# Packing the first transfers of an eight-core vision tower in DRAM, and splitting one of them

**Profiler page.** One profiled execution on the slowest core, in us unless ns is written; L12 is line 12 of the kernel. 1 busy time (PEld: TensorE's weight loads), 2 busy tenths in 40 slices (PEclk: granted clock), 3 DMA queues, 4 the chain that ended last, 5 costly groups with the idle time before them and its releaser, 6 DMA issues.

```text
span 61.3 us, 1251 instructions; the slowest of 8 cores (59.9 to 61.3 us)
## 1 busy us (share of the span) xinstructions
PE 53.5 (87%) x480; PEld 47.2 (77%) x480; DVE 27.3 (45%) x97; ACT 22.7 (37%) x64; POOL 12.7 (21%) x37
## 2 busy tenths in 40 slices
PE   4999359898999799999999999999999999999400
PEld 3786339588896677879868869999999999999300
DVE  1000004949969624156979753689511511000650
ACT  2600000457479453337919233902610110132900
POOL 6920007639408960000004000300000000000000
PEclk9999999999999999999999999999999999999999
DMA  0799999998999999899951000000000000000001
GB/s 0 219 236 220 257 296 320 312 315 298 245 326 305 396 353 337 300 342 332 348 215 49 0 0 0 0 0 11 0 0 0 0 0 0 0 11 0 0 0 54
DMA packets 2550, 9.34 MB, mean 152 GB/s; under 512 B 452, under 2 KB 880, under 8 KB 1776
## 3 DMA queue, kind: packets, MB, share of 16 engines
q1 hardware_dynamic: 2480, 9.19, 48.1%
q10 hardware_dynamic: 64, 0.06, 0.3%
HBM read 9.17 MB, written 0.08 MB: 151 GB/s over the span
## 4 chain that ended last, share of the span: by engine, by line
PE 64%; DVE 14%; DMA 12%; ACT 2%; issue 2%; SPq 1%; DVEq 0%; ACTq 0%
PE psum L612 20%; DMA embed_sb<-in_embed 12%; PE psum L310 8%; PE psum L579 5%; PE psum L301 4%; PE psum L553 3%; PE psum L466 3%; PE psum L319 3%; PE psum L408 2%; DVE prod L838 2%; DVE psum L840 2%; PE psum L326 2%; PE psum L341 2%; PE psum L363 2%; SPq L267 1%
## 5 line engine op out<-in xcount | busy, mean ns | idle before, releaser
L612 PE MATMUL psum<-wide,w_sb 128*128 128x128 f32 (+1 forms) x112 | 14.6, 270 | 0.0
L612 PEld LDWEIGHTS psum<-wide,w_sb 128*128 128x128 f32 x112 | 14.0, 192 | 0.0
L301 PE MATMUL psum<-still 128*128 128x256 bf16 x50 | 8.2, 311 | 0.9 <-POOL still L1045 0.9
L301 PEld LDWEIGHTS psum<-still 128*128 128x128 bf16 x50 | 5.5, 115 | 2.0 <-POOL still L1045 0.9
L579 PE MATMUL psum<-wo_sb,wide 128*76 128x128 f32 x32 | 5.9, 274 | 0.0
L341 PE MATMUL psum<-embed_sb 128*76 128x128 f32 x24 | 3.2, 278 | 1.9 <-DMA embed_sb<-in_embed 1.9
L804 DVE BATCH_NORM_STATS2 stats<-psum 76x6 f32<-76x128 f32 x2 | 0.5, 295 | 8.8 <-PE psum L341 8.8
L341 PEld LDWEIGHTS psum<-embed_sb 128*76 128x76 f32 x24 | 2.6, 147 | 2.3 <-DMA embed_sb<-in_embed 2.3
L758 ACT ACTIVATE wide<-up_b 128x76 f32<-128x76 f32 x6 | 1.5, 264 | 7.0 <-DVE up_b L988 7.0
L988 DVE TENSOR_TENSOR up_b<-psum,b_tok 128x76 f32<-128x76 f32 x5 | 1.2, 238 | 6.4 <-PE psum L612 6.1
L669 ACT ACTIVATE hc0T<-psum 128x76 f32<-128x76 f32 x2 | 0.4, 233 | 9.0 <-PE psum L354 9.0
(11 more groups left out here) (198 smaller groups left out, 101.5 us busy)
## 6 DMA issues: line engine op xcount, KB each, us to landing
w_sb<-in_w SPq DMA_DIRECT2D x4, 1024.0 KB, 18.6
wl_sb<-in_wl SPq DMA_DIRECT2D x1, 1024.0 KB, 10.6
wo_sb<-in_wo SPq DMA_DIRECT2D x1, 1024.0 KB, 14.7
embed_sb<-in_embed SPq DMA_DIRECT2D x3, 332.0 KB, 6.0
wqkv_sb<-in_wqkv SPq DMA_DIRECT2D x3, 256.0 KB, 6.1
w_sb<-in_w SPq DMA_DIRECT2D x1, 640.0 KB, 8.3
const_sb<-in_const SPq DMA_DIRECT2D x1, 217.5 KB, 5.7
out<-y SPq DMA_DIRECT2D x1, 80.0 KB, 1.7
```

What stands on the lines that cost most here:

```text
L301: mm(o, still[:, :].to_broadcast([P, P]), still[:, :].to_broadcast([P, WARM]), start=not started, stop=not started, skip_group_check=True)
L612: last = mm(o[:, 0:n], w1_sb[:, f, c * NX + e, :], xm[:, e, c, 0:n], start=(k == 0), stop=(k == NX * EC - 1), skip_group_check=True)
```

**Timings so far.**

- time, median of three runs: 62.9 us
- profiled execution: time: 63.14 us
- its span on the slowest core (core 0): 61.3 us
- spans of the eight cores: 59.9 to 61.3 us
- TensorE busy: 53.5 us, 87%
- granted TensorE clock, mean of core 0: 1.0
- embedding table, median from issue to landing of a third (332 KB): 6.0 us
- query, key, value weights, the same for one of three (256 KB): 6.1 us
- output and feed-forward weights of layer 0, in one transfer (640 KB): 8.3 us
- the chain that ended last, share in embedding transfers: 12%

**Reference program.**

```python
patches = x.reshape(B, C, nph, PATCH, npw, PATCH).transpose(0, 2, 4, 1, 3, 5)
patches = patches.reshape(B, nph * npw, C * PATCH * PATCH)
proj = jnp.einsum('bnd,ed->bne', patches, W) + b
out = jnp.concatenate([cls, proj], axis=1) + pos_embed
...
h = h + _L0_attn_ref(_layernorm(h, axis=-1), Wq, Wk, Wv, Wo, ...)   # differential attention
h = h + _L0_ffn_ref(_layernorm(h, axis=-1), weight, disha)
h = h + _L1_attn_ref(_layernorm(h, axis=-1), q_proj, k_proj, v_proj, o_proj)   # causal
h = h + _L1_ffn_ref(_layernorm(h, axis=-1), W_router, W1, b1, Wo, ...)   # one of four experts per row
```

**Patch.** The host lays out three inputs anew, so that what one transfer reads is one piece of DRAM: the table in three pieces, the query, key and value weights in three, the expert weights in four. Before, a transfer read from each partition's row of DRAM a part, and the next part of that row belonged to another transfer. What lands in SBUF, and where, is the same. The output weights of attention 0 (wo0, 256 KB) and the feed-forward weights (w0f, 384 KB) are two inputs and two transfers instead of one, and ScalarE waits for the first alone.

```diff
+        d_wo0 = sem("d_wo0")
...
         @block.sync
         def _(sp):
             for i in range(len(TOK_LOADS) - 1):
-                c = slice(TOK_LOADS[i], TOK_LOADS[i + 1])
-                sp.dma_start(embed_sb[:, c], embed[:, c]).then_inc(d_embed[i], 16)
+                sp.dma_start(embed_sb[:, TOK_LOADS[i]:TOK_LOADS[i + 1]], embed[i]).then_inc(d_embed[i], 16)
             sp.wait_ge(d_embed[0], 16)
             sp.dma_start(const_sb[:], const).then_inc(d_const, 16)
             for i in range(3):
-                sp.dma_start(wqkv_sb[:, i], wqkv[:, i]).then_inc(d_qkv[i], 16)
-            sp.dma_start(w0_sb[:], w0).then_inc(d_w0, 16)
+                sp.dma_start(wqkv_sb[:, i], wqkv[i]).then_inc(d_qkv[i], 16)
+            sp.dma_start(wo0, w0o).then_inc(d_wo0, 16)
+            sp.dma_start(w0_sb[:, EC:], w0f).then_inc(d_w0, 16)
             sp.dma_start(wl1_sb[:], wl1).then_inc(d_l1, 16)
             for i in range(BP):
                 n = NX * FC
                 sp.dma_start(b1_sb[i * n:(i + 1) * n, :], b1).then_inc(d_b1, 16)
             sp.dma_start(wr_sb[:], wr).then_inc(d_small, 16)
             for i in range(FC // 2):
-                sp.dma_start(w1_sb[:, 2 * i:2 * i + 2], w1[:, 2 * i:2 * i + 2]).then_inc(d_w1[i], 16)
+                sp.dma_start(w1_sb[:, 2 * i:2 * i + 2], w1[i]).then_inc(d_w1[i], 16)
                 if i == 0:
...
-            act.wait_ge(d_w0, 16)
+            act.wait_ge(d_wo0, 16)
             row_means(wo0, nm_o0)
...
-    embed = [np.ascontiguousarray(np.concatenate([patches[i], tok_w], 2)) for i in range(CORES)]
+    thirds = len(TOK_LOADS) - 1
+    embed = [np.ascontiguousarray(np.concatenate([patches[i], tok_w], 2).reshape(P, thirds, PC // thirds, T + E)
+                                  .transpose(1, 0, 2, 3)) for i in range(CORES)]
...
     wqkv = np.stack([chunks(np.concatenate([a(L0_attn_Wq)[:, o], a(L0_attn_Wk)[:, o]], 1)) for o in half]
-                    + [chunks(L0_attn_Wv)], 1)
-    w0 = np.concatenate([chunks(L0_attn_Wo), chunks(a(L0_ffn_weight).T),
-                         np.concatenate([a(L0_ffn_disha)] * 2, 0)[:, None, :]], 1)
+                    + [chunks(L0_attn_Wv)], 0)
+    w0f = np.concatenate([chunks(a(L0_ffn_weight).T), np.concatenate([a(L0_ffn_disha)] * 2, 0)[:, None, :]], 1)
     wl1 = np.stack([chunks(a(w).T) for w in (L1_attn_q_proj, L1_attn_k_proj, L1_attn_v_proj, L1_attn_o_proj)], 1)
-    w1 = a(L1_ffn_W1).reshape(NX, EC, P, FC, P).transpose(2, 3, 1, 0, 4).reshape(P, FC, EC * NX, P)
+    w1 = a(L1_ffn_W1).reshape(NX, EC, P, FC, P).transpose(2, 3, 1, 0, 4).reshape(P, FC // 2, 2, EC * NX, P).transpose(1, 0, 2, 3, 4)
 
```

More of the change, by code:

```diff
@@ L70, with tower_kernel @@
           "tie": NX, "fmask": FC}
-def tower_kernel(nc, embed, rows_sel, const, wqkv, w0, wl1, wr, b1, w1, wo2, gamma, out):
+def tower_kernel(nc, embed, rows_sel, const, wqkv, w0o, w0f, wl1, wr, b1, w1, wo2, gamma, out):
     with ExitStack() as ctx:
@@ L1180 @@
         at += width
-    shared = {"rows_sel": rows, "const": const, "wqkv": wqkv, "w0": w0, "wl1": wl1,
+    shared = {"rows_sel": rows, "const": const, "wqkv": wqkv, "w0o": chunks(L0_attn_Wo), "w0f": w0f, "wl1": wl1,
               "wr": chunks(L1_ffn_W_router), "b1": a(L1_ffn_b1).reshape(NX * FC, P), "w1": w1, "wo2": chunks(L1_ffn_Wo),
@@ L1186 @@
     nc = bacc.Bacc("TRN2", target_bir_lowering=False, num_devices=CORES)
-    shapes = [("embed", (P, PC, T + E))] + [(name, v.shape) for name, v in shared.items()]
+    shapes = [("embed", embed[0].shape)] + [(name, v.shape) for name, v in shared.items()]
     args = [nc.dram_tensor(f"in_{name}", shape, F32, kind="ExternalInput").ap() for name, shape in shapes]
```

**Estimate beforehand.** The start was taken to be bound by the three embedding-table transfers, with the gain capped at 0.9 us by a core that does not wait for them. Sum: 62.9 - 0.4 = 62.5 us, range 61.7 to 63.1 us.

**Outcome.** Faster: a run takes 0.55% less time than it did.

The changed kernel takes 62.47 us, the median of 22 runs (62.23 to 62.89), against 62.89 us before (22 runs). The ratio is 0.9945 with a 95% interval of 0.9925 to 0.9964: faster, by about 0.35 us by this ratio and 0.42 us by the medians, and well within 2%. Executions in a slower state that the kernels here fall into now and then (one of the 22 before, 65.48 us) are left out of all ratios, and of the medians and counts of the experiments.

What follows compares the result with a forecast made beforehand.

Steps and rivals of the forecast that it cites:

- the bound by a core that gains nothing: Core 1, spanning 60.4 us without a table wait, soon sets the time: the slowest core falls at most 0.9 us from 61.3.
- the share of less than half: Of the possible 0.9 us on the slowest core, 0.4 us was counted on, as the same engines write the same rows.
- the waits for the second and the last third: At the embedding start on the slowest core, TensorE lost 1.9 us in these two table waits, the longer 1.1 us.
- the other first weights are not waited for: Packed query, key, value and feed-forward weights gain nothing on the path; attention 0's output weights landing earlier never reaches the end.
- The feared loss: Packed rows send all sixteen DMA engines into one DRAM stretch; table 1.1 us later, 64.0 us; slower by over 2%: 0.04.

**Why the prediction was right, and which of its steps missed.**

The forecast was 62.5 us, in a range of 61.7 to 63.1 us, for a table whose rows can be read more densely. Measured were 62.47 us, 0.9945 of the time before (0.9925 to 0.9964): the direction and the part of the kernel were right, the size partly by luck, and two steps on the way missed.

**The main cause is the packed embedding table, and in it the closeness of its rows.** With the table alone packed and everything else as before, the kernel took 62.49 us against 63.21 us on the same chip, a ratio of 0.987 (0.982 to 0.992). With everything changed but the table, it stayed at the time before: 0.998 (0.992 to 1.004), and 1.009 (0.996 to 1.022) in a second run. Counting cores says the same: with close rows 4 of 296 core spans reach 61.0 us (2 of 176 with the whole change, 0 of 40 with the table alone, 2 of 80 with rows that nearly touch); with the rows 7,968 bytes apart it is 36 of 168 in the kernel before and 18 of 72 with the rest of the change in place. TensorE's clock does not explain it: of the 36 late cores of the kernel before none has a mean granted clock under 0.986, while two of the 4 with close rows have 0.972.

**What about the layout matters was open in the prediction and is now narrower.** A transfer's rows have 2,656 bytes. Strides (from the start of one row to the next) of 2,656 and 2,720 bytes gave 62.5 us. A stride of 7,968 bytes gave 63.03 us even when each transfer had a region of DRAM of its own, 1.0004 of the kernel before beside it. So touching rows are not needed, and separate regions are not enough. A stride of 23,904 bytes gave 62.87 us, 0.996 of the time before (0.991 to 1.001): no slower, but whether it is as slow is open, with 6 of 56 late cores against 22 of 72 in the kernel before beside it. Where between 2,720 and 7,968 bytes it turns, and what in the memory makes it, was not tried. The number of bytes and the packets of the table stayed the same.

The Trainium skill, "DMA: Bandwidth & Descriptors", section "Latency and other measured facts", reports DRAM copies that slow down when the rows of a tile lie a large power of two apart, and advises padding of the pitch or a contiguous layout. The contiguous layout helped here too, 0.987 of the time with the table alone, though the pitch before, 7,968 bytes, is no power of two.

**Right: the bound by a core that gains nothing.** The prediction held that a core which does not wait for the table would soon set the time, because its own warm-up is long. In the one profile of the changed kernel this is not reached yet: the slowest core, with 60.7 us, still waited 0.3 us for the table, and the three cores without any wait for it span 60.3 and 60.4 us. But with two thirds of the table left out, the wait for them with it, and the same 24 matmuls run on the first third again, the kernel took 62.45 us, no less than the changed kernel: 0.994 of the time before in both cases. In the profile of that run what is left is the start of TensorE; what held the slowest cores of its other executions, up to 60.9 us, is not shown. The slowest core of that run needed 4.45 us for its 20 warm-up matmuls, 222 ns each, and had its embedding done at 9.19 us; the fastest needed 3.89 us and was done at 8.15 us. The same kind of matmul took 112 ns in the ten that follow the embedding (1.12 us). That is a factor of two, as between TensorE's two levels of 1.2 and 2.4 GHz, though the record gives a granted clock of 1.00 for the core with the slow start, so the clock is inferred from the lengths alone. The Trainium skill, "TensorE: Matmul & The Clock Gate", section "What's actually happening", says that the engine starts at the lower level and that the point at which it rises varies between runs; the lengths agree, and here the end of the embedding varies by 1.04 us between two cores of one run.

**Right in size, by luck in part.** The prediction took the slowest core, 61.3 us, to be at most 0.9 us above a core that gains nothing, 60.4 us, and counted on 0.4 us of that. The medians differ by 0.42 us. Nothing in the rows fixed the share of less than half, so that it came out this close is luck; on another occasion the table alone brought 0.7 us (62.49 against 63.21 us).

**Missed: that the first third of the table can cost, and what is queued behind it.** The prediction took the loss from the waits for the second and the last third, 1.9 us on the slowest core of the one profile it had. That holds for this profile, where the first third took 3.2 us on the slowest core and 4.1 us at most. In the run with everything changed but the table the slowest core lost 1.2 us to the first third, which landed 5.2 us after its issue, and only then did the queue issue the constants and the weights, so that 0.6 us for the query and key weights came on top. With rows 23,904 bytes apart the first third took 5.2 us on the slowest core as well, and 5.0 us in regions of its own at the old distance; with gaps of 64 bytes between the rows no core's took more than 4.3 us, and in the changed kernel 4.2 us. These are single profiles, and by the one of the kernel before a strided table need not bring its first third late: why it did in the others stays open. A late first third thus delays what is queued behind it, and the prediction had counted only TensorE's own waits for the table.

**Missed: that the other first weights are not waited for.** The prediction held that nothing on the way to the end waits for the query, key and value weights, or for the output weights of attention 0. In the profile before no matmul did. In the changed kernel the matmuls of two cores wait 0.8 and 0.6 us for the query and key weights, and give back some of what the table brought; neither was the slowest. In the run with gaps of 64 bytes between the rows of the table and the output weights still in one transfer with the feed-forward weights, that transfer was in the chain of the slowest core, and TensorE waited 0.9 us for what ScalarE makes of it. No core has this wait in the profiles of the changed kernel and of everything changed but the table, both with the split, nor in the one of the kernel before, without it. So the split can take a wait away that the prediction left out. It does not show in the time: the table alone, without the split, took 62.49 us and the whole change 62.47 us, on different occasions.

**The feared loss did not come.** That dense rows could bring all DMA engines into the same stretch of DRAM, and the table 1.1 us later, is refuted by the 62.49 us with the table alone packed, and in the one profile of the changed kernel no third of the table took more than 6.8 us to land, where the longest before took 7.3 us.

**What to carry to other kernels.**

Where the first transfers gate everything, lay out in DRAM what one transfer reads so that its rows lie close together, and look at all cores over many runs: such a change shows in how often a core is late (2 of 176 spans of 61.0 us or more instead of 36 of 168 here), less in the fastest run (0.2 us). Before the next step on the same wait, leave most of the transfer out once: 0.9941 of the time before without two thirds of the table, against 0.9945 with them, says that hardly anything more is to be had from these two thirds.

**What was not expected of the hardware.**

Each row of 2,656 bytes is one run of DRAM at any distance, and the packets of the table are the same. Yet with each third in a region of its own, going from 7,968 to 2,720 bytes between the starts of rows took the share of late cores (61.0 us or more) from 10 of 64 to 2 of 80, while three times 7,968 bytes did not raise it (6 of 56).

With two thirds of the table left out, TensorE's record of the granted clock showed 1.00 on the slowest core in a stretch in which warm-up matmuls took 222 ns each instead of 112 ns. The lengths of equal matmuls, not that column, show the slow start here.
